# Moving the ln of the softplus behind the next step's gelus in a sorted mixture-of-experts integrator

**Trace summary.** The page is one execution under the profiler, slowest core; times in us unless marked ns, Lnnn a source line. Parts: engine busy times, 40 slices in busy tenths (PEclk is TensorE's granted clock), DMA queues, the critical chain, the costliest instruction groups (busy, mean ns, idle before and its releaser), DMA issues. The chain is left out here.

```text
span 1475.0 us, 20657 instructions
## 1 busy us (share of the span) xinstructions
PE 1187.4 (81%) x5835; PEld 838.8 (57%) x5835; DVE 938.6 (64%) x1863; ACT 636.8 (43%) x1496; POOL 400.9 (27%) x363
## 2 busy tenths in 40 slices
PE   3659999989999987975769562505999999999993
PEld 2447777666777766864769561302555555554642
DVE  5978888767888864434323457510577877878774
ACT  2543333323333332322235532202677777777771
POOL 2532222101222201232764346363012112021302
PEclk9869999998999998985579885655899999999995
DMA  3001111001111106920356401244010101111100
GB/s 102 1 18 33 32 32 34 27 1 35 37 32 32 32 8 139 154 49 0 122 149 199 128 1 36 85 140 132 14 45 27 60 15 43 39 48 30 29 1 1
DMA packets 103843, 78.97 MB, mean 54 GB/s; under 512 B 24923, under 2 KB 93631, under 8 KB 103644
## 3 DMA queue, kind: packets, MB, share of 16 engines
q1 hardware_dynamic: 98684, 67.28, 18.3%
q0 software_dynamic: 5088, 10.83, 2.1%
HBM read 43.03 MB, written 23.17 MB: 45 GB/s over the span
## 5 line engine op out<-in xcount | busy, mean ns | idle before, releaser
L696 POOL TENSOR_TENSOR grad_h_hl<-grad_h,grad_h_hl 128x512 fp32r<-128x512 f32 x64 | 83.1, 1298 | 347.3 <-ACT grad_h_hl L675 347.3
L2300 PE MATMUL bank<-dyn_w,expert_hidden 128*128 x320 | 132.5, 497 | 0.0
L683 ACT CAST grad_r_hl<-bank 128x128 fp32r<-128x128 f32 x64 | 17.1, 268 | 220.9 <-PE bank L646 220.9
L2178 POOL DMA_INDIRECT out<-result,row_number x40 | 40.2, 1005 | 195.4 <-DVE result L2430 186.3
L2416 DVE TENSOR_SCALAR softplus<-ctrl_b 128x1152 f32<-128x1152 f32 (+1 forms) x40 | 34.5, 863 | 67.3 <-ACT ctrl_b L2384 67.3
L638 PEld LDWEIGHTS bank<-grad_hT,theta_proj 128*128 128x128 f32 x512 | 68.6, 195 | 6.6 <-ACT grad_hT L678 0.8
L638 PE MATMUL bank<-grad_hT,theta_proj 128*128 128x128 f32 x512 | 69.3, 279 | 0.0
L1489 ACT ACTIVATE moe_hT<-bank,b_by_feature 128x128 f32<-128x128 f32 x156 | 44.6, 368 | 55.3 <-PE bank L1457 55.3
L705 DVE SCALAR_TENSOR_TENSOR grad_s<-grad_sig,bank 128x512 f32<-128x512 f32 x64 | 44.0, 688 | 37.6 <-ACT grad_sig L669 37.6
L619 PE MATMUL bank<-grad_dval,grad_k 128*128 128x512 f32 x128 | 65.5, 593 | 0.0
L621 PE MATMUL bank<-grad_dgate,grad_k 128*128 128x512 f32 x128 | 65.4, 592 | 0.0
(11 more groups left out here) (483 smaller groups left out, 3402.2 us busy)
## 6 DMA issues: line engine op xcount, KB each, us to landing
tile_w<-expert_w_rows SPq DMA_DIRECT2D x80, 128.0 KB, 2.4
tile_w1T<-w1T_rows SPq DMA_DIRECT2D x39, 256.0 KB, 3.4
grad_kT<-kT SPq DMA_DIRECT2D x66, 128.0 KB, 2.0
token_rows_sorted<-zeros SPq DMA_DIRECT2D x1, 5440.0 KB, 54.1
grad_k<-ktok SPq DMA_DIRECT2D x64, 64.0 KB, 1.8
w_natural<-L_ffn_w SPq DMA_DIRECT2D x16, 256.0 KB
token_rows<-token_rows_sorted SPq DMA_DIRECT2D x10, 288.0 KB, 5.9
sorted_in<-zeros SPq DMA_DIRECT2D x1, 2574.0 KB, 36.3
```

Source lines behind the costliest of these rows:

```text
L696: nc.gpsimd.tensor_tensor(hp[a][:, 1, :], h[a][:, :], hp[a][:, 0, :], ALU.subtract).then_inc(m["h_low"], 1)
L2300: last = nc.tensor.matmul(cb[:, c0:CTRL], hp[u][:, s, cols], g.w2flat[:, at], start=False, stop=True)
```

**Old kernel.**

- time, median of 3 runs: 1479.85 us (1477.8 to 1490.64)
- the profiled execution: 1476.74 us, span 1475.0 us
- mean granted TensorE clock: 0.873
- TensorE busy: 1187.4 us (81%)
- VectorE busy: 938.6 us (64%)
- ScalarE busy: 636.8 us (43%)
- GpSimd busy: 400.9 us (27%)
- ln of the dynamics (L2350): 20 of 1.483 us, each behind a table load of 1.283 us; the loads start between 1038.4 and 1438.2 us

**Computes.**

```python
def _inl(ctrl, xs, vs, mu):
    a, b, g = jnp.split(ctrl, 3, axis=-1)
    v_next = jax.nn.sigmoid(a) * vs - jax.nn.softplus(b) * (xs - mu)
    x_next = xs + DT * jax.nn.sigmoid(g) * v_next
    return (x_next, v_next)
...
for _ in range(ITERS):                       # ITERS = 2
    ctx = jnp.concatenate([integrated, v], axis=-1)
    shared_ctrl = _gelu(ctx @ shared_w1 + shared_b1) @ shared_w2 + shared_b2
    x_sh, v_sh = _inl(shared_ctrl, integrated, v, mu)
    ctrl = _experts(ctx_e, flat_idx, expert_w1, expert_b1, expert_w2, expert_b2)   # two of eight experts a token
    x_r, v_r = _inl(ctrl, x_e, v_e, mu)      # then weighted by flat_w and summed over the two
    x_next = sw * x_sh + (1.0 - sw) * x_r
    v_next = sw * v_sh + (1.0 - sw) * v_r
    halt = jax.nn.sigmoid(_gelu(integrated @ halt_w1 + halt_b1) @ halt_w2 + halt_b2)
    integrated = integrated + halt * (x_next - integrated)
    v = v + halt * (v_next - v)
refined = _gelu(integrated @ refine_w1 + refine_b1) @ refine_w2 + refine_b2
out = xf + integration_weight * refined
```

**Change tried.** ScalarE's function for the softplus is split. The exps stay at the end of their step. The ln of a step is issued in the next step, behind its gelus and ahead of the tiny Exp that loads the table for tanh; the ln of the last step follows that step. Nothing changes on the other engines.

```diff
-                def softplus(o):
+                def exponentials(o):
 
                     for part, cols in enumerate((slice(0, EARLY), slice(EARLY, SEQ))):
                         act.wait_ge(m["min_ready"], o * 2 + part + 1)
                         nc.scalar.activation(L[:, :, cols], L[:, :, cols], ACT.Exp).then_inc(m["exp_ready"], 1)
+
+                def logarithms(o):
                     act.wait_ge(m["exp_ready"], o * 2 + 2)
                     nc.scalar.activation(L[:, :, :], L[:, :, :], ACT.Ln, bias=1.0).then_inc(m["ln_ready"], 1)
...
                     gelu(2, g.hs[u][0:ONE, :], ONE, g.b1s[:, 0:1])
+                    if o:
+                        logarithms(o - 1)
 
                     wait(act, m["table_ready"], o)
                     nc.scalar.activation(k.act_scratch[:, 1:2], k.act_scratch[:, 0:1], ACT.Exp).then_inc(m["table_ready"], 1)
...
-                    softplus(o)
+                    exponentials(o)
...
                 for i in range(ROUNDS):
                     for n in range(4):
                         step(i, n)
+                logarithms(ROUNDS * 4 - 1)
```

**Outcome.** New time over old: 1.0639, so slower.

The changed kernel took 1576.74 us (1572.17 to 1579.62, 4 runs) beside 1479.05 us of the kernel before (4 runs): a ratio of 1.0639 (95% interval 1.058 to 1.0698), 97.7 us slower. The profiled execution has a span of 1570.4 us beside 1475.0, at a mean granted TensorE clock of 0.847 beside 0.873. ScalarE's busy time is the same, 635.3 us beside 636.8.

What follows compares the result with a forecast made beforehand. It took the dynamics stage, twenty steps of about 21 us, as paced by TensorE in a ring with VectorE and ScalarE. Step losses of +10.5 us a round, by five rounds +50, gave 1527 us, between 1501 and 1548.

Steps and rivals of the forecast that it cites:

- ScalarE saves nothing: Dynamics stage: ScalarE's work not reduced, still three table loads a step; ln and its load, 1.28 + 1.48 us, only move.
- The gain at the hidden banks: Refining steps: gelus start 2.8 us earlier, so TensorE no longer waits for a hidden bank, 16.3 us in all.
- The late velocity and state: Behind first-iteration integrates: VectorE must await ln, TensorE stalls; +5 us in one step, about 3.5 in the one before.
- the sum: Four steps of a dynamics round together lose 10.5 us; by five rounds +50 us, a little less in the first.

Runs made afterwards that it cites:

- another form: The changed kernel with only six matmuls of no use ahead of the wait for the velocity in step 1 of a round; 1567.9 us (one run).

**Why the direction was right and the size too small.**

In the dynamics stage twenty steps of about 21 us run one after the other, four to a round: iteration 0 for chunks 0 and 1, then iteration 1 for both, written (0,0), (0,1), (1,0), (1,1). The first two of a round also hold the refining layers of the round before (they "refine"). TensorE, ScalarE and VectorE wait for each other's results in a ring, and TensorE transposes each step's new state, and after iteration 0 its velocity, near the end of the next step.

**Main cause.** Issued behind the next step's gelus, ln ends 5.8 to 7.3 us later at full clock, VectorE can't integrate an iteration-0 step before it, and so TensorE stalls ahead of the transposes of the velocity and the state; behind the stalls it mostly works at half clock. A round of four steps took 82.72 us before, at a granted clock of 1.00 (20.21 + 21.92 + 21.16 + 19.43), 94.80 us with the change and the stalls filled with matmuls whose results nobody reads, also at 1.00 (25.03 + 26.88 + 22.49 + 20.40), and 102.33 us with the change alone (33.32 + 26.39 + 22.21 + 20.41). The first difference, 12.08 us a round, is the ring of waits; over five rounds, less the 0.97 us of the very first step, which has no ln behind it, that is about 59 us. This is an estimate from one round of each, and 56 us if the last three steps are taken from the changed kernel, as the matmuls of no use may cost a little themselves. The rest of the 95.4 us between the two spans, about 36 us, is what this reckoning leaves for TensorE's clock: 31 us from the first step's last exp on (490.5 beside 399.8 us, less the 59), 6.5 us up to that exp, less 1.8 us in the tail. The 6.5 us are not shown to be the change's: they passed ahead of the first moved ln, with TensorE at 0.50 and busy throughout, and in another run of the changed kernel this exp ended at 1037.21 us, earlier than the 1038.39 of the kernel before. That the clock is a part of its own is shown on one chip, where the filled form took 1553.0 us and the changed kernel 1584.8.

**ScalarE saves nothing: right.** Its busy time is 635.3 us after, 636.8 before; there are 20 lns with a table load of 1.283 us each in both.

**The gain at the hidden banks: right.** TensorE's wait for the first gelu's bank fell from 16.3 to 2.1 us, and was outweighed.

**The late velocity and state: right in mechanism, a little small in size.** The prediction put ln, velocity and state of the iteration-0 steps on the path of the ring. For step (1,0) it gave +5 us; at full clock the trace has 26.88 us instead of 21.92, +4.96, and in the changed kernel VectorE sat idle for 8.44 us in this step until ln. For (0,1), the step ahead of it, it gave +3.5 us, and at full clock this step took 25.03 us instead of 20.21, +4.8. For (1,1) and (0,0) it gave +1.5 and +0.5 us, and they lost 1.33 and 0.97. The sum is 12.1 us a round where the prediction had 10.5. The largest miss is in (0,1). There the read of the refined result out of the single transpose bank stands behind VectorE's velocity and state, and it, not the velocity, released TensorE. In VectorE's timeline of the changed kernel the velocity ended at 1268.40 us and this read at 1269.60, 1.2 us later:

```profile
1267.71 0.69 DVE L2478 SCALAR_TENSOR_TENSOR vel<-sum_v,x_minus_mu 128x512 f32<-128x512 f32 x1
1268.92 0.68 DVE L2435 TENSOR_TENSOR result<-token_rows,bank 128x512 f32<-128x512 f32 x1
```

**The failed step: the sum priced every matmul as in the trace before, at full clock.** The prediction added stalls and regained waits and kept the durations between them. In step (0,1) that misses 33.32 - 25.03 = 8.3 us a round. The step's hidden layers ran for 10.5 us at a granted clock of 0.51, which is 1.2 GHz, behind a stall of 1.64 us ahead of the state's transposes; then TensorE stood for 5.71 us and did the next 5.8 us of work at 0.51 again. So +3.5 us for this step became +13. The 50 us of the sum are near the 59 us of the ring alone; the range up to 1548 us had no room for the clock, for which the sum has no term.

The two halves of the change, run apart, show the same step failing. With only the iteration-1 lns late, the kernel took 1505.6 us (ratio 1.0212, 1.0036 to 1.0389), where an extra 8 us were expected: most other steps came as expected, but step (0,1) ran its hidden layers at 0.51 behind the same 1.64 us stall. With only the iteration-0 lns late it took 1564.7 us in its one run, and the work behind the 5.71 us stall ran at 0.51 there too. From the first step's last exp to that of the last step the iteration-0 half cost 75.9 us and the iteration-1 half 23.3. So the half whose integrate has next to nothing to do ahead of ln carries most of the loss.

The Trainium skill, in TensorE: Matmul & The Clock Gate, section "What's actually happening", says that a gate sets TensorE's clock by how busy it has been lately. The stretch at 0.51 behind the 5.71 us stall, and the 31.8 us that useless matmuls gave back, agree with it. The 24.89 us at 0.50 at the start of the stage in the changed kernel, with TensorE busy throughout, don't: there the measurement decides.

**What stays open.** The filled form still had low stretches: 41 us at its start at 0.50, and its last step at 0.76, with no stall ahead of it longer than 1.64 us. The kernel before, too, ran step (0,0) once in 21.86 us at 0.84 with TensorE busy throughout, and its other full rounds took 1.4 to 4.2 us longer than its fastest. And the 1.64 us stall was once followed by a step (0,1) at 1.00. What sets off those low stretches, and how the 36 us split into stalls of this change and chance, isn't shown. A form that takes the waits away instead of filling them was not tried.

**What to carry to other kernels.**

Before an operation is moved behind another on one engine, ask who consumes its result and how much that engine can do without it: here VectorE had 6 us of work ahead of ln in iteration 1 and under 1 us in iteration 0, and the iteration-0 half of the change cost most. Where TensorE is the pacing engine, a forecast of new stalls should be priced twice, once as the wait and once with the work behind it at 1.2 GHz, and the range should reach to the second sum. A clock effect can be told from a wait by filling the stall with matmuls of no use: if the time falls and the granted clock behind the stall rises, the clock was a part of the loss.

**What the runs showed of the hardware.**

A stall needn't be long to be followed by a low clock. Behind 1.64 us of waiting at the same place of the round, TensorE ran at 0.51 for 10.5 us, busy throughout, in the changed kernel, and for 13.5 us, 12.76 us of them busy, with the iteration-1 lns alone moved. It isn't certain either: in one round of another form the step behind the same stall ran at 1.00. Twelve matmuls a round of some 0.4 to 0.9 us, whose results nobody reads, made the changed kernel 31.8 us faster on the same chip.
